# Which row the empty places of an expert block gather in a mixture-of-experts stage

**Profiler page.** The page is one execution under the profiler, slowest core; times in us unless marked ns, Lnnn a source line. Parts: engine busy times, 40 slices in busy tenths (PEclk is TensorE's granted clock), DMA queues, the critical chain, the costliest instruction groups (busy, mean ns, idle before and its releaser), DMA issues. The chain is left out here.

```text
span 1341.2 us, 67180 instructions; the slowest of 8 cores (1314.3 to 1341.2 us)
## 1 busy us (share of the span) xinstructions
PE 1025.5 (76%) x27736; PEld 963.1 (72%) x27736; DVE 970.4 (72%) x5403; ACT 690.9 (52%) x3653; POOL 177.7 (13%) x377
## 2 busy tenths in 40 slices
PE   4577766478888899997999999999998226965720
PEld 3477646467777789997999999999998225965610
DVE  6588875478976678887888888888888775543434
ACT  4488865366654455554555555555555214543300
POOL 5244400000000000000000000000000304432173
PEclk9799996689999999998999999999999558998855
DMA  8300000213320000000000000000000206399710
GB/s 177 75 7 7 6 2 2 61 56 97 97 76 4 3 4 5 5 4 4 4 5 5 4 5 4 5 5 4 5 4 4 65 0 149 77 45 36 39 53 23
DMA packets 48378, 41.49 MB, mean 31 GB/s; under 512 B 5501, under 2 KB 41350, under 8 KB 48012
## 3 DMA queue, kind: packets, MB, share of 16 engines
q1 hardware_dynamic: 45117, 31.25, 9.0%
q0 software_dynamic: 2944, 5.82, 7.4%
HBM read 31.60 MB, written 5.45 MB: 28 GB/s over the span
## 5 line engine op out<-in xcount | busy, mean ns | idle before, releaser
L779 PE MATMUL zX<-hist,room 128*128 128x64 f16 x5376 | 241.0, 195 | 55.9 <-DVE hist L986 41.6
L779 PEld LDWEIGHTS zX<-hist,room 128*128 128x128 f16 x5376 | 190.6, 98 | 83.2 <-DVE hist L986 77.2
L779 PE MATMUL zY<-hist,room 128*128 128x64 f16 x5376 | 233.1, 194 | 0.3 <-issue 0.3
L779 PEld LDWEIGHTS zY<-hist,room 128*128 128x128 f16 x5376 | 190.1, 99 | 0.4 <-issue 0.4
L779 PE MATMUL zZ<-hist,w 128*128 128x64 f16 x3720 | 147.5, 193 | 0.0
L779 PEld LDWEIGHTS zZ<-hist,w 128*128 128x128 f16 x3720 | 132.7, 98 | 0.0
L779 PE MATMUL zX<-room 128*128 128x64 f16 x2772 | 120.8, 194 | 9.3 <-issue 9.3
L779 PE MATMUL zY<-room 128*128 128x64 f16 x2772 | 120.7, 194 | 3.9 <-issue 3.9
L779 PE MATMUL zZ<-RHS,bw 128*128 128x64 f16 x620 | 119.7, 193 | 2.9 <-DVE hist L995 2.9
L995 DVE TENSOR_TENSOR hist<-state,hist 128x64 f16<-128x64 f32 x599 | 112.9, 219 | 0.4
L899 ACT ACTIVATE tcZ<-state 128x64 f32<-128x64 f32 x155 | 39.8, 257 | 129.8 <-DVE state L978 129.8
(11 more groups left out here) (293 smaller groups left out, 2993.7 us busy)
## 6 DMA issues: line engine op xcount, KB each, us to landing
stage<-in_L_ffn_W SPq DMA_DIRECT2D x32, 512.0 KB, 4.5
yrows<-work SPq DMA_DIRECT2D x60, 64.0 KB
own<-x SPq DMA_DIRECT2D x115, 4.0 KB
room<-in_rows SPq DMA_DIRECT2D x2, 800.0 KB
room<-in_rows SPq DMA_DIRECT2D x4, 384.0 KB
stage<-in_L_attn_W SPq DMA_DIRECT2D x2, 512.0 KB, 6.9
stage<-in_L_attn_U SPq DMA_DIRECT2D x1, 1024.0 KB, 10.8
work<-zrows,tokens POOLq DMA_INDIRECT x60
```

The costliest lines, as they stand in the source:

```text
L779: return pe.matmul(out, weights, moving, start=start, stop=stop, skip_group_check=True)
```

**Old kernel.**

| what | value |
|---|---|
| time, median of 3 | 1348.89 us |
| profiled execution, its own time | 1343.04 us |
| its span, slowest core (core 1) | 1341.2 us |
| spans of the 8 cores | 1314.3 to 1341.2 us |
| PE busy | 1025.5 us (76%) |
| DVE busy | 970.4 us (72%) |
| ACT busy | 690.9 us (52%) |
| POOL busy | 177.7 us (13%) |
| DMA work<-zrows,tokens on the chain that ended last | 7% of the span |

**Task.**

```python
gw = _topk_gate(x @ wg_group, GK, G)            # GK = 2 of G = 4 groups
z = _layernorm(x, ln_g, ln_b)
for g in range(G):
    iw = _topk_gate(z @ wg_inner[g], EK, E)     # EK = 2 of E = 8 experts
    moe = jnp.zeros_like(z)
    for e in range(E):
        h = jax.nn.relu(z @ W1[g, e] + b1[g, e])
        moe = moe + iw[:, e:e + 1] * (h @ W2[g, e] + b2[g, e])
    y = _layernorm(z + moe, gln_g[g], gln_b[g])
    out = out + gw[:, g:g + 1] * y
return out.reshape(b, t, d) + inp
```

**Modification.** Empty places name their own row number.

The token numbers in the list begin at 1, so that 0 in the product means that a place is empty. VectorE then makes the table in two operations: `spare` is the partition's number plus 1 where the product is 0 and 0 elsewhere, and `tokens` is the product minus 1 plus `spare`. A place with a token names the same token as before; an empty place in row s names row s where it named row 0. What empty places bring is read by nobody afterwards, in either kernel. The number of blocks, gathers and matmuls stays as it was.

```diff
+        spare = sb("spare", [P, NBW])
...
-            pool.iota(tokii[:, :], pattern=[[P, NT]], base=0, channel_multiplier=1).then_inc(consts, 1)
+            pool.iota(tokii[:, :], pattern=[[P, NT]], base=1, channel_multiplier=1).then_inc(consts, 1)
...
-            pool.wait_ge(tokens_done, 1)
+            pool.wait_ge(tokens_done, 2)
...
-            pe.wait_ge(tokens_done, 1)
+            pe.wait_ge(tokens_done, 2)
...
-            nc.vector.tensor_scalar(valid[:, :], tokid[:, NT - 1:NT], float(N), None, ALU.is_lt).then_inc(iota_done, 1)
+            nc.vector.tensor_scalar(valid[:, :], tokid[:, NT - 1:NT], float(N), None, ALU.is_le).then_inc(iota_done, 1)
...
-            nc.vector.tensor_copy(tokens[:, :], pT[:, 0:NBW]).then_inc(tokens_done, 1)
+
+            nc.vector.tensor_scalar(spare[:, :], pT[:, 0:NBW], 0.0, tokid[:, 0:1], ALU.is_equal, ALU.mult)\
+                .then_inc(tokens_done, 1)
+            dve.wait_ge(tokens_done, 1)
+            nc.vector.scalar_tensor_tensor(out=tokens[:, :], in0=pT[:, 0:NBW], scalar=-1.0, in1=spare[:, :], op0=ALU.add,
+                                           op1=ALU.add).then_inc(tokens_done, 1)
```

**Outcome.** New time over old: 0.9574, so faster.

The changed kernel takes 1292.16 us (median of 3 runs, 1291.68 to 1293.11) against 1348.89 us: 56.7 us less, ratio 0.9574 with a 95% interval of 0.9516 to 0.9632.

The account below looks back on a forecast made before the run. The prediction took DMA to bound the late stretch of the expert stage. Its terms, 39.4 + 4 + 4 - 0.4 = 47 us, all on the path, gave 1302 us, with a range of 1289 to 1317 us.

Parts of the forecast that it names:

- Cause and direction: Late gathers of the expert stage: empty blocks' 128 rows all read row 0, slowing transfers; faster by over 1%, chance 0.94.
- The late blocks: Last 23 steps between expert-stage gathers, 3.47 us each, would take 1.76 us each: 39.4 us saved.
- The end of the queue: Four gathers still in the ring at the expert stage's end would land sooner: an estimated 4 us saved.
- The first blocks: Stall of 6.42 us before the gather at 1141.01 us, from half-empty blocks or weight loads; half counted, with aftermath 4 us.
- The aftermath: What follows the 6.42 us stall before the gather at 1141.01 us; half counted, within the 4 us for stall and aftermath.
- The price: Second small VectorE operation and one semaphore step on the token list's path: 0.4 us added.
- The strongest rival: Late transfers slow for a reason row numbers don't touch (expert copies or row stores): 1349.3 us; within 1% had chance 0.05.

**Why the prediction was right, and where it was too small.**

**Cause and direction held.** The prediction said that the 60 gathers of the expert stage come in two gaits, that the last 20 or so bring blocks without a token whose 128 places all read row 0, and that this repeated row makes the DMA slow. That is the main cause, and shown: with everything of the change in place but row 0 put back the kernel took 1337.3 us, the same as the kernel before on that chip (ratio 0.9979, 0.9934 to 1.0023), while the change itself takes 1292.16 us against 1348.89. With every empty place on row 513 it took 1337.9 us, so it is the repetition and not the place. A packet of the gather queue fell from 1.68 to 0.12 us of an engine's time.

The Trainium skill, page HBM Reference, section Latency, gives an access to HBM as 0.2 us on average and 2 us under high load. The packets of this trace, each of four reads, held an engine for 0.12 us with the places spread over rows and for 1.68 us with all on one row; that is an engine's busy time and not the latency of one access, so no run here shows the page's two figures themselves. The core moved less in the slow stretch (37 GB/s) than in the quick one (75 GB/s), so what was loaded was the one row and not the memory as a whole.

**The late blocks: 39.4 us were forecast.** The step was that the last 23 steps between gathers, 3.47 us each, would take the 1.76 us of the blocks before them. They took 1.82 us on the slowest core and saved 37.9 us; on the other die 1.74 us. Once the gathers are quick, TensorE sets the pace (29.85 of 31 us busy). The step held, and its size was 1.5 us too high.

**The end of the queue: 4 us were forecast, 4.4 us measured.** The step was that the last four gathers, issued ahead of TensorE, land sooner too (from the last block's gather to the first of the final ones, 19.03 to 14.65 us).

**The first blocks: this term was mis-sized.** The prediction knew a stall of 6.42 us among the first 20 gathers, left open whether half-empty blocks or the weight loads beside them made it, and counted half, 4 us. The first 19 steps went from 43.05 us (core 1 before) to 34.61 us (core 7 after), 8.4 us. With own row numbers behind the first 32 blocks alone and row 0 kept inside them, the kernel took 1296.8 us, and these steps 37.7 to 42.6 us on seven of eight cores; in the changed kernel none has more than 34.6. So the stall belongs to the empty places of the experts' first blocks. In that kernel it made some 5 us of the whole; the pair of profiled cores shows more, since core 1 was one of only two cores that had it before (41.0 and 43.1 us, the rest 32.9 to 35.2). How much of the 56.7 us it made was not measured by itself. The aftermath that the prediction counted in is a fall of TensorE's clock: on core 1 before, TensorE sat idle for 5.35 us in wait for a gather, and in the 3.31 us of the next step its granted clock was 0.50 (1.2 of 2.4 GHz), in the 2.58 us of the one after it 0.73, though TensorE was busy throughout both. Steps of 7.37, 3.31 and 2.58 us stood where the changed kernel has 1.78, 1.70 and 1.73, so 5.6 us were the stall and some 2.5 us the clock behind it.

**The price: 0.4 us were forecast.** The added VectorE operation takes 284 ns and starts 0.3 us ahead of the one that makes the list, so 0.3 us. In the whole time it does not show: the kernel that keeps it and reads row 0 was no slower than the kernel before.

**The sum.** 47 us were forecast; the profiled spans differ by 52.1 us. The missing 5.1 us are 4.4 us of the first blocks, 0.4 us of the end of the queue, and 3.4 us because core 7 reached its first gather 3 us earlier than core 1 where 0.4 us later was forecast, less 1.5 us of the late blocks, 0.3 us of the 17 steps before them and 1.3 us of a longer ending. The 3 us and the 1.3 us are differences between two cores, and nothing in the change accounts for them. The medians differ by 56.7 us, 4.6 us more, chiefly because the profiled execution of before took 1343.04 us, 5.9 us under its median, and that of after only 0.5 us under its own. No run shows a saving behind this part: the kernel before scatters (1345.34 to 1355.31 us in 3 runs, and a median of 1344.2 us over 12 on another chip). The time is within the range, 10 us under the likeliest value. Of the 9.7 us between the 47 forecast and the 56.7 measured the mis-sized first blocks explain less than half; the rest is difference between cores and scatter, and that it still lay within the range was luck.

**The other side.** The strongest rival, a slowness that row numbers don't touch, had a price of 1349.3 us. The change took 1292.16 us, and with nothing but row 0 put back the slowness returned (1337.3 us), so the copies and stores beside the gathers are not what made them slow.

**What to carry to other kernels.**

Look at what padding reads. A placeholder index that is the same for every empty place turns a gather into many reads of one row: here 128 reads of one row of 512 bytes held the 16 DMA engines for 3.45 us and reads of 128 distinct rows for 0.24 us, and spreading the placeholders over four rows was already enough. The sign in the profile was a DMA share near 1 at a low rate (0.96 at 37 GB/s), beside a stretch of the same work with a share of 0.37 at 77 GB/s.

**What the runs showed of the hardware that was not expected.**

- **The penalty is not in proportion to the readers.** 128, 64 and 32 reads of each row, on one, two and four rows, cost a gather 3.45, 1.15 and 0.25 us of 16 engines. In proportion it would have been 3.45, 1.7 and 0.9 us.
- **Partly empty blocks stall in some executions of a core and not in others.** The same stretch of 19 steps took 32.9 us on one core and 43.1 us on another before the change, with one program but other tokens. Nor is it the tokens alone: core 1 took 43.1 us there and 33.8 us when the changed kernel had row 0 put back, so that every place read the same row as before. In one profiled execution of each kernel, of the eight cores 2 took 37 us or more with row 0 everywhere, 7 with row 0 in the first 32 blocks alone, 5 with row 513, 3 with two rows, and none with four rows or 128. Why the number of cores differs was not settled.
- **The ending differs between cores by up to 12 us, before the change and after it.** From the first final gather to the end core 7 took 65.1 us after the change and core 1 52.7 us, with the same instructions; before the change core 1 took 63.8 us and core 7 52.6. The chain of core 7 after the change has waits of VectorE whose end the profile puts down to nothing of its own core. The longest (start, length, both in us):

```profile
1258.60 6.12 another core or an unknown queue
```

The slowest core before had one of nearly the same length:

```profile
1307.56 6.07 another core or an unknown queue
```

What VectorE waits for there stays open.
